# Sums in products of 260 columns, last experts placed by load in smaller places, and their rows' space cleared two stages earlier

## The edit

In the sums ScalarE writes the weights of a group behind its rows, and the two products per q have 260 columns each. In the last mixture the capacities change, all eight experts are ordered by load, the first expert's weights are asked for when the order is known, and the rows' DRAM space is cleared at the start of the convolution's edges. The first mixture keeps its capacities and its order.

```diff
@@ -1657,7 +1657,8 @@
         route_in, logged, folded, rows1_made = (s.sem(n) for n in ("route_in", "logged", "folded", "rows1_made"))
         bias_in, acc_zero, bias_done = s.sem("bias_in"), s.sem("acc_zero"), s.sem("bias_done")
         hot_made, msg_made, summed, added = s.sem("hot_made"), s.sem("msg_made"), s.sem("summed"), s.sem("added")
-        wts_put = s.sem("wts_put")
+        wts_put, behind = s.sem("wts_put"), s.sem("behind")
+        half = W // 2
         order, pre, expd = s.sem("order"), s.sem("pre"), s.sem("expd")
         attrs_kept, dst_in = s.sem("attrs_kept"), s.sem("dst_in")
         attrs_in = [s.sem(f"attrs_in{b}") for b in range(2)]
...
@@ -1720,7 +1721,8 @@
                     g = rows.ORDER[n]
                     tile = nc.vector.value_load(m.tile0[0:1, g:g + 1], min_val=0, max_val=NT - 1)
                     dve.wait_ge(summed, n + 1)
-                    nc.vector.tensor_tensor(acc[:, tile, :], acc[:, tile, :], sum_p[n % 2][0:TR, 0:W],
+                    own = acc[:, tile, :].rearrange("p (k c) -> p k c", k=2)
+                    nc.vector.tensor_tensor(own, own, sum_p[n % 2][0:TR].rearrange("p (k c) -> p k c", k=2)[:, :, 0:half],
                                             ALU.add).then_inc(added, 1)
                     dve.wait_ge(added, n + 1)
 
...
@@ -1817,6 +1819,8 @@
                     row = rows.recs[:, g, :].rearrange("p (q w) -> p q w", w=REC0)[:, :, 1]
                     nc.scalar.copy(row_p[n % 2], row)
                     nc.scalar.copy(wts_p[n % 2], wts[:, g]).then_inc(wts_put, 1)
+                    rows.arrived(act, n)
+                    nc.scalar.copy(rows.rows(n)[:, :, D:W], wts[:, g].rearrange("p (q h) -> p q h", q=Q)).then_inc(behind, 1)
                     if n % 16 == 15 and n // 16 < n_chunks:
                         pack(n // 16)
                     if n == 69:
...
@@ -1859,11 +1863,11 @@
                     pe.wait_ge(msg_made, n + 1)
                     if n >= 2:
                         pe.wait_ge(added, n - 1)
+                    pe.wait_ge(behind, n + 1)
                     for q in range(Q):
-                        nc.tensor.matmul(sum_p[b][0:TR, 0:D], hot[:, b, q], rows.rows(n)[:, q, 0:D], start=(q == 0),
-                                         stop=(q == Q - 1))
-                        last = nc.tensor.matmul(sum_p[b][0:TR, D:W], hot[:, b, q], wts[:, g, q * H:(q + 1) * H],
-                                                start=(q == 0), stop=(q == Q - 1))
+                        for k in range(2):
+                            last = nc.tensor.matmul(sum_p[b][0:TR, k * 512:k * 512 + half], hot[:, b, q],
+                                                    rows.rows(n)[:, q, k * half:(k + 1) * half], start=(q == 0), stop=(q == Q - 1))
                     last.then_inc(summed, 1)
                 pe.wait_ge(route_in, 16 * route.n_loads)
                 for t in range(NT):
...
@@ -1876,11 +1880,26 @@
 
 
 
-CAPS = {1: [256, 256, 256, 224, 192, 192, 160, 128], 2: [512, 512, 448, 384, 360, 336, 324, 324]}
+CAPS = {1: [256, 256, 256, 224, 192, 192, 160, 128], 2: [512, 400, 366, 336, 324, 312, 303, 264]}
 FIXED_FIRST = 1e6
 
 
-def mixture(nc, m, name, layer, gated, w1s, w2, route, sides, finish, b1=None, b2=None, coming=None):
+class ClearedRows:
+
+
+    def __init__(self, nc, name, K):
+        self.slots = sum(CAPS[K])
+        self.lines = -(-self.slots // P)
+        self.dram = nc.dram_tensor(f"{name}_rows", [self.lines * P + K * N, D], F32).ap()
+        self.zeroed = nc.alloc_semaphore(f"{name}_rows_zeroed")
+
+    def clear(self, sp, zeros):
+
+        sp.dma_start(self.dram[0:self.lines * P, :].rearrange("(p s) (k d) -> p (s k) d", p=P, k=2),
+                     mid(zeros, 1, 2 * self.lines)).then_inc(self.zeroed, 16)
+
+
+def mixture(nc, m, name, layer, gated, w1s, w2, route, sides, finish, b1=None, b2=None, coming=None, cleared=None):
 
 
     n_exp = w2.shape[0]
...
@@ -1911,7 +1930,8 @@
     CT = max(tiles)
     J = K * NT
     slots = sum(caps)
-    rows_dram = nc.dram_tensor(f"{name}_rows", [slots + K * N, D], F32).ap()
+    rows_dram = cleared.dram if cleared is not None else nc.dram_tensor(f"{name}_rows", [slots + K * N, D], F32).ap()
+    fixed_first = not gated
     with Stage(nc, name) as s:
         W_all = s.sb("W", [P, 2, n1 * KC * F + FC * D])
         W1 = [[W_all[:, b, k * KC * F:(k + 1) * KC * F].rearrange("p (c f) -> p c f", c=KC) for k in range(n1)]
...
@@ -1966,6 +1986,9 @@
             s.sem(n) for n in ("turned", "xt_kept", "up_done", "gate_made", "hid_made", "y_kept", "y_stored", "act_past"))
         y_done = [s.sem(f"y_done{b}") for b in range(2)]
         scattered = s.pool_dma_sem(f"{name}_scattered")
+        turns_made = s.sem("turns_made")
+        if cleared is not None:
+            zeroed = cleared.zeroed
         per_load = 16 * (n1 + 1)
         b2_loaded = [s.sem(f"b2_loaded{b}") for b in range(2)]
 
...
@@ -1984,11 +2007,15 @@
             def _(sp):
                 if b1 is not None:
                     sp.dma_start(b1_rows[:], b1.rearrange("e (c p) -> (e c) p", p=P)).then_inc(r_loaded, 16)
-                sp.wait_ge(zeros_made, 1)
-
-                sp.dma_start(rows_dram[0:slots, :].rearrange("(p s) d -> p s d", p=P),
-                             mid(zeros[:], 1, slots // P)).then_inc(zeroed, 16)
-                load_weights(sp, 0, 0)
+                if cleared is None:
+                    sp.wait_ge(zeros_made, 1)
+                    sp.dma_start(rows_dram[0:slots, :].rearrange("(p s) d -> p s d", p=P),
+                                 mid(zeros[:], 1, slots // P)).then_inc(zeroed, 16)
+                if fixed_first:
+                    load_weights(sp, 0, 0)
+                else:
+                    sp.wait_ge(turns_made, 1)
+                    load_weights(sp, nc.sync.value_load(turn_i[0:1, 0:1], min_val=0, max_val=n_exp - 1), 0)
                 load_bias(sp, 0, 0)
                 if b1 is not None:
                     sp.wait_ge(r_loaded, 16)
...
@@ -2022,8 +2049,8 @@
                 o.link(nc.vector.tensor_scalar(tie_r[:], m.iota_row[0:TR, 0:n_exp], -1.0, float(n_exp), ALU.mult, ALU.add))
                 o.mark(nc.vector.tensor_copy(down[:], tie_r[:]))
                 o.settle()
-                o.mark(nc.vector.memset(tie_r[:, 0:1], FIXED_FIRST))
-                o.settle()
+                if fixed_first:
+                    o.link(nc.vector.memset(tie_r[:, 0:1], FIXED_FIRST))
                 route.choose(nc, dve, o, m.logits[:].rearrange("p (t e) -> p t e", t=NT), hits, wts, tmp, small, shifted, expd,
                              down[:])
                 o.settle()
...
@@ -2056,7 +2083,7 @@
                 o.mark(nc.vector.tensor_reduce(turn_f[:], exp_at[:], AX.X, ALU.add))
                 o.link(nc.vector.tensor_tensor(at_rank[:], at_rank[:], mid(slot_r[:], 1, n_exp), ALU.mult))
                 o.link(nc.vector.tensor_reduce(slot_e[:], at_rank[:], AX.X, ALU.add))
-                o.mark(nc.vector.tensor_copy(turn_i[:], turn_f[:]))
+                nc.vector.tensor_copy(turn_i[:], turn_f[:]).then_inc(turns_made, 1)
                 o.link(nc.vector.tensor_tensor(rank[:], by_choice, mid(cap_e[:], 1, J), ALU.mult))
                 o.link(nc.vector.tensor_reduce(cap_j[:], rank[:], AX.X, ALU.add))
                 o.link(nc.vector.tensor_tensor(rank[:], by_choice, mid(slot_e[:], 1, J), ALU.mult))
...
@@ -2610,6 +2637,7 @@
                 by_group = rec_dram.rearrange("(g p q) w -> p g (q w)", p=P, q=Q)
                 sp.dma_start(recs[:, 0:FIRST], by_group[:, 0:FIRST]).then_inc(loaded0, 16)
                 sp.dma_start(recs[:, FIRST:G1], by_group[:, FIRST:G1]).then_inc(loaded, 16)
+                coming_rows.clear(sp, zeros[:].bitcast(F32))
                 sp.wait_ge(loaded0, 16)
                 sp.wait_ge(loaded, 16)
 
...
@@ -3098,10 +3127,10 @@
                     attention(nc, m, "mix1", *w1, share1(153, ER), held=held,
                               filters=filters)
             convolution(nc, m, filters, i["L1_gnn_W1_s"], i["L1_gnn_W1_v"], i["L1_gnn_W2_s"], i["L1_gnn_W2_v"], T1, rec1,
-                        i["L1_ffn_router_w"])
+                        i["L1_ffn_router_w"], rows1)
         clear_semaphores(nc)
         mixture(nc, m, "moe1", 1, True, [i["L1_ffn_w_gate"], i["L1_ffn_w_up"]], i["L1_ffn_w_down"],
-                Top2(i["L1_ffn_router_w"]), (none, none), lambda *y: collect_and_store(nc, m, "out", *y, out))
+                Top2(i["L1_ffn_router_w"]), (none, none), lambda *y: collect_and_store(nc, m, "out", *y, out), cleared=rows1)
 
 
 def kernel(**inputs):
```

More of the change, by code:

```diff
@@ L1894, in mixture @@
         over = m.over[0:1, layer:layer + 1]
-        sparse_experts(nc, m, name, gated, w1s, w2, route, n_exp, K, caps, left, over, wts, fetch, y_dram, sides, b1, b2, coming)
+        sparse_experts(nc, m, name, gated, w1s, w2, route, n_exp, K, caps, left, over, wts, fetch, y_dram, sides, b1, b2, coming, cleared)
```

(9 more changed lines are left out.)

## What the kernel has to compute

```python
# graph attention, layer 0; 40,000 edges and 1250 self loops, 8 heads of 64
ea = jnp.exp(alpha - amax[dst])
denom = jax.ops.segment_sum(ea, dst, num_segments=n)
w = ea / jnp.maximum(denom[dst], 1e-16)
out = jax.ops.segment_sum(w[:, :, None] * x_l[src], dst, num_segments=n)
# mixture, layer 1; 1250 rows of 512, H = 1024, E = 8, K = 2
logits = flat @ router_w.T
topk_vals, topk_idx = jax.lax.top_k(logits, K)
topk_w = jax.nn.softmax(topk_vals, axis=-1)
g = jnp.einsum('sd,edh->esh', flat, w_gate)
u = jnp.einsum('sd,edh->esh', flat, w_up)
y = jnp.einsum('esh,ehd->esd', jax.nn.silu(g) * u, w_down)
out = jnp.einsum('esd,se->sd', y, dense_w)
```

## Where the time went without the edit

| | before |
|---|---|
| median of 3 runs | 3934.43 us |
| profiled execution, its own time | 3929.83 us |
| profiled execution, span | 3928.0 us |
| mean granted TensorE clock | 0.927 |
| PE busy / DVE / ACT / POOL | 3346.3 / 2234.4 / 1547.0 / 2012.8 us |
| bytes moved by DMA | 459.60 MB |

### One profiled run, no edit

The page is one execution under the profiler, slowest core; times in us unless marked ns, Lnnn a source line. Parts: engine busy times, 40 slices in busy tenths (PEclk is TensorE's granted clock), DMA queues, the critical chain, the costliest instruction groups (busy, mean ns, idle before and its releaser), DMA issues. The chain is left out here.

```text
span 3928.0 us, 42398 instructions
## 1 busy us (share of the span) xinstructions
PE 3346.3 (85%) x12635; PEld 1865.5 (47%) x12636; DVE 2234.4 (57%) x3266; ACT 1547.0 (39%) x4448; POOL 2012.8 (51%) x1871
## 2 busy tenths in 40 slices
PE   7888987999919999546795899999999973999994
PEld 7885433444405554434673344444444442445552
DVE  7762255999958877611313788888888831010111
ACT  3121105999920010211320777777777751000000
POOL 2777776777646777766677444444444402000002
PEclk9998998999959999678897999999999995999997
DMA  3002027888857777266211433333333406222422
GB/s 88 3 3 45 3 49 204 243 237 239 207 137 214 224 213 212 50 199 208 41 10 20 133 96 93 90 95 96 91 91 96 93 8 248 104 92 81 158 78 86
DMA packets 230715, 459.60 MB, mean 117 GB/s; under 512 B 93166, under 2 KB 103494, under 8 KB 230298
## 3 DMA queue, kind: packets, MB, share of 16 engines
q0 software_dynamic: 119360, 302.91, 29.6%
q1 hardware_dynamic: 108569, 150.40, 11.8%
q10 hardware_dynamic: 2624, 4.26, 0.3%
HBM read 408.05 MB, written 48.61 MB: 116 GB/s over the span
## 5 line engine op out<-in xcount | busy, mean ns | idle before, releaser
L2827 PE MATMUL edges_sum_p<-edges_msg,edges_hot 128*125 128x512 f32 x1408 | 627.4, 599 | 1.6 <-DVE all_XT L2685 1.6
L171 POOL DMA_INDIRECT rec<-sent_recs,sent_place x330 | 401.7, 1217 | 186.3 <-issue 101.4
L2625 POOL DMA_INDIRECT edges_rows_g<-T,edges_idx x352 | 410.7, 1167 | 153.2 <-issue 84.0
L171 POOL DMA_INDIRECT rec<-sent_recs,all_place x320 | 389.6, 1217 | 135.7 <-issue 105.6
L2827 PEld LDWEIGHTS edges_sum_p<-edges_msg,edges_hot 128*125 128x125 f32 x1408 | 257.2, 187 | 310.7 <-issue 300.3
L2161 PE MATMUL moe_up_p<-moe_xt,moe_W 128*128 128x512 f32 (+10 forms) x1280 | 395.8, 471 | 5.6 <-ACT moe_hid L2200 4.0
L2814 PE MATMUL edges_w_p<-filters_wf,edges_ht 128*128 128x512 f32 x704 | 320.3, 598 | 4.2 <-ACT edges_w_p L2755 4.2
L1503 POOL DMA_INDIRECT gat_xl<-XL,all_recs x264 | 260.9, 988 | 122.5 <-issue 78.9
L2743 ACT ACTIVATE edges_msg<-edges_msg,edges_recs 128x128 f32<-128x128 f32 x1056 | 317.7, 387 | 3.4 <-DVE edges_msg L2674 3.4
L2161 PEld LDWEIGHTS moe_up_p<-moe_xt,moe_W 128*128 128x128 f32 x1280 | 240.7, 193 | 163.4 <-issue 89.9
L2324 POOL DMA_INDIRECT all_XN<-moe_y,moe_all_fetch x10 | 12.0, 1196 | 573.2 <-issue 573.2
(11 more groups left out here) (493 smaller groups left out, 6491.6 us busy)
## 6 DMA issues: line engine op xcount, KB each, us to landing
moe_W<-in_L_ffn_W SPq DMA_DIRECT2D x16, 1024.0 KB, 8.6
moe_W<-in_L_ffn_w_gate SPq DMA_DIRECT2D x8, 2048.0 KB, 7.9
moe_W<-in_L_ffn_w_up SPq DMA_DIRECT2D x8, 2048.0 KB, 13.5
moe_W<-in_L_ffn_w_down SPq DMA_DIRECT2D x8, 2048.0 KB, 18.5
scores_rows_r<-scores_rows SPq DMA_DIRECT2D x14, 750.0 KB
moe_rows<-moe_zeros SPq DMA_DIRECT2D x1, 6400.0 KB
edges_rows_g<-T,edges_idx POOLq DMA_INDIRECT x352, 3.7
rec<-sent_recs,sent_place POOLq DMA_INDIRECT x330, 2.6
```

The source lines that it names most:

```text
L171: self.nc.gpsimd.indirect_dma_start(out=self.dram[:, :], out_offset=IndirectOffsetOnAxis(ap=self.place[:, j:j + 1], axis=0), in_=self.recs ...
L2625: nc.gpsimd.indirect_dma_start(out=rows_g[:, b, q, :], out_offset=None, in_=table[:, :], in_offset=IndirectOffsetOnAxis(ap=idx[:, b, q:q + ...
L2827: last = nc.tensor.matmul(sum_p[0:TR, part * 512:(part + 1) * 512], hot[:, b, q], msg[:, b, q, F1 + part * 512:F1 + (part + 1) * 512], sta ...
```

## On the chip

The edit saved 1.4% of the run time.

The kernel with the change takes 3878.22 us, the median of 4 runs (3874.6 to 3882.61), against 3934.11 us before (4 runs on the same chip). The ratio is 0.9858, 95% interval 0.9841 to 0.9875: 56 us faster.

What follows compares the result with a forecast made beforehand. The prediction took a different engine to bind each stage: GpSimd the sums, TensorE the experts, while the last scatter waited for the clearing. 3934 - 12 - 24 - 7 + 2 = 3893 us; it predicted 3894, range 3880 to 3908.

Steps and rivals of the forecast that it cites:

- Experts: Last experts, TensorE hardly ever idle: 383 fewer columns x 64 passes save 21 us, one down tile fewer 3: 24 us together.
- Sums: Sums stage: GpSimd's gathers, 5.0 us a group, bind; most of its 15.2 us wait for TensorE goes: 12 us saved.
- Start of the last experts: Before the last experts: first scatter no longer waits for the clearing, 7 us saved; asking later for first weights costs nothing.
- Added: Edges and sums: clearing shares queues with the edges' first gathers, and ScalarE gets a copy per group: 2 us allowed.
- The way to a slower end that was named: Last experts: an expert overflows its closer place, so the dense branch runs: about 1670 us more, near 5560 us.
- The miss of 3870 us that was named: Sums stage: if GpSimd's pace was itself held by TensorE, the kernel would take 3870 us; no separate chance given.

## Review

### Why the prediction was wrong

The main cause of the measured outcome is the smaller capacities of the last mixture. With only the old capacities put back into the kernel after, it took 3928.4 us against 3878.2, and the stretch from the first up product to the last output of the experts went from 495.2 back to 544.3 us, its length before the change.

**Experts: the mechanism right, the size wrong by a factor of two. This is the step that failed.** The prediction said that TensorE is hardly ever idle in the last experts and that the time falls with the columns of their places, 383 columns x 64 passes x 0.85 ns = 21 us, and 3 us for one tile fewer, 24 us together. The 0.85 ns were taken from a row that counts passes (29.02 us for 67 of them), but the 64 are products (8 blocks of hidden columns, 2 weight matrices, 4 parts of the depth). An f32 product is recorded as two passes, so an expert has 128, as the trace before had it too: its group of 324 columns has 256 for two experts. 383 x 128 x 0.84 ns is 41 us; summed over the rows, the up products take 345.3 us before and 304.4 after, 40.9 less. One tile of the down products has 16 passes at 0.43 us, where the prediction counted 8, and there are 416 of these passes where there were 432: 6.9 us less. Together that is 48 us, and the stretch measured 49.1; the last 1 us is not assigned. The same prediction counted the sums properly (two products as four passes of 260 columns): the slip was in one term, and the check that would have caught it is to multiply count by price and compare with the busy time of the group.

The Trainium skill, page "FP8 and Floating Point Precision", section "TensorE Precision Notes", counts four passes through the array for true FP32. The trace shows two records of 0.84 ns a column each at a granted clock of 1.00, which is 2.4 GHz, so two cycles a column each and four in all; the two agree.

**Sums: right in kind, 9 us instead of 12.** The prediction held that the 5.0 us that GpSimd takes to issue a group's gathers bind the stage, and that little of TensorE's saving would reach the end, only most of a 15.2 us wait of GpSimd for summed groups. TensorE lost 54 us of busy time in the stage, and the stage became 8.8 us shorter. With the old sums alone put back the stage was 8 us longer. With four small writes on GpSimd ahead of each group's gathers, which made GpSimd 0.57 us slower a group, it was 40.2 us longer, against 39 that this pace gives. What was too high is how much of the wait goes. Five of its six parts were the usual pause of 0.3 us between two gathers, and the long one fell from 13.7 to 6.5 us, not to nearly nothing. The prediction had the sum of the fourteenth group 11 us sooner, at TensorE's own 3.5 us a group. From the first product to the gather that waits for that sum there were 65.7 us before (1182.6 to 1248.3) and 58.2 after (1181.9 to 1240.1), 7.5 us less. VectorE's adds show the pace while the rows are there: 1197.10, 1201.17 and 1204.69, two groups in 7.6 us, 3.8 a group. Both engines are all but full at this pace: VectorE has 3.65 us of work in each group (0.69, 0.67 and 2.28) and waits 0.48 us in every second one, and TensorE is idle for 0.34 us in two groups.

**Start of the last experts: 7 us forecast, 6.1 measured.** The prediction took off the whole time from the places to the first scatter, which waited for the clearing. The scatter now follows the places after 1.2 us, where it took 7.3. That the later request for the first weights costs nothing was right: the first up product waits last for its turned rows.

**Added: 2 us forecast, 4.8 measured in the edges.** The prediction said that the clearing shares the queues with the first gathers. In the trace it goes by another queue (q1, the gathers by q0), and what they share is the DMA engines: from 2146 to 2190 us, over the first rows of the edges, the packets of q1 took 75.4% of their time and those of q0 24.6%, where before the change it was 37.9% and 31.3% in the matching 44 us. The clearing writes 5888 KB there. The gathers in that stretch landed 7.3 to 8.3 us after their issue, with a median of 7.6 (3.6 to 7.4 before, median 5.4), and VectorE waited a second time. With the clearing put back to the mixture that wait was gone and the edges were 3.4 us shorter, but the scatter was 4.9 us later, and the kernel's ratio to the one before was 0.9857 against 0.9858, each to within 0.0017 or 7 us. So the moved clearing, worth 5 us in the forecast, was worth 1 to 2 us by the traces and nothing that the times resolve. The Trainium skill, page "DMA: Bandwidth & Descriptors", section "Queues, rings and completion order", says that each DMA engine takes turns packet by packet between the queues that have work; the longer landing times beside the clearing agree with that, but no run here tests it.

**Left out: the clock in the nodes.** 4.9 us of the profiled execution were lost after the edges, at a mean granted clock of 0.80 instead of 0.86. The traces do not point to the clearing: with the old sums put back and the clearing still in the edges the same stretch took 113.2 us, as short as the 113.3 before, and with the new sums and the clearing put back it took 117.0. The four kernels with the new sums had 115.8 to 118.2 us, the two with the old ones 113.2 and 113.3. One profile of each does not show whether that is chance or a cost of the new sums; if it is their cost, they were worth about 4 us and not 9.

With the right count the sum would have been 3934 - 12 - 48 - 7 + 2 = 3869 us. The measured 3878 lies 9 us above it: in the traces the sums gave 3 us less and the edges cost 3 us more than forecast, the start of the experts gave 1 us less, and the clock took 5 (some 2 us more than the times show). So the time came out only 2 us below the forecast range because these misses hid part of the 24 us by which the experts were under-priced; that is luck. The way to a slower end that was named, an expert with more rows than its closer place, did not come about: no instruction of the dense branch is in the trace. The miss of 3870 us that was named, for a GpSimd held back by TensorE, does not describe what happened, and its size does not follow from the prediction's own numbers: all of the 70 us that it counted for TensorE in place of the 12 would have given 3835.

### What to carry to other kernels

Before a price from a row is multiplied, see what the row counts (products or passes), and check count x price against the busy time of the group: 128 x 0.43 us for the 55 us of a 512-column expert would have shown the factor of two at once. Where TensorE is never idle, fewer columns come out whole at the end; where another engine hands out the data at its own pace, 54 us off TensorE were worth 8. A clearing that is taken out of a wait still has to be written; beside small gathers it cost 3.4 to 4.8 us here and saved 4.9 to 6.1.

### What the runs showed of the hardware

A pass of 8 columns cost far more than its columns. Two f32 products of 512 and 8 columns, four passes, took 1.08 us from start to start. The experts' price for the two passes of 512 columns is 0.86 (2 x 0.43), so a pass of 8 columns cost 0.11 us by estimate. Two products of 260 columns took 0.90 us for the same 520: in a group of 16 passes the last starts 3.36 us after the first, which is 0.224 a pass.

The granted clock in a stage of small products with gaps changed within one profile and differed between the kernels. In the nodes the same two passes of 375 columns took 0.79 us in one place and 1.46 in the next, in the kernel after:

```profile
3205.11 0.79 PE L3011 MATMUL nodes_u_p<-nodes_agg_t,nodes_w 128*128 128x375 f32 x2
...
3213.58 1.46 PE L3011 MATMUL nodes_u_p<-nodes_agg_t,nodes_w 128*128 128x375 f32 x2
...
3233.76 1.46 PE L3011 MATMUL nodes_u_p<-nodes_agg_t,nodes_w 128*128 128x375 f32 x2
```

The granted clock was 1.00 in the stretch around the first (3204.0 to 3206.4) and 0.50 around the second (3213.5 to 3215.0), which are 2.4 and 1.2 GHz; between them TensorE had stood idle for 3.35 us, waiting for VectorE. Over six kernels that have the same work there, the stretch from the last `edges_vy` product to the logits went with its mean granted clock: 113.3 us at 0.86 and 113.2 at 0.84, then 115.8 at 0.82, 117.0 at 0.81, and 118.1 and 118.2 at 0.80.
